# Input normalisations on GpSimd, new positions in the order of work, and two down products in halves around the router's chain

**Trace summary.** How to read it: one execution, slowest core, us unless ns; L and a number is a source line. 1 busy time by engine, 2 the same in 40 slices (tenths; PEclk the granted TensorE clock), 3 DMA queues, 4 the chain that set the end, 5 groups by cost and what they waited for, 6 DMA issues and landing times. The chain is left out here.

```text
span 239.7 us, 3419 instructions; the slowest of 8 cores (236.6 to 239.7 us)
## 1 busy us (share of the span) xinstructions
PE 221.1 (92%) x1209; PEld 150.2 (63%) x1209; DVE 122.7 (51%) x207; ACT 110.1 (46%) x192; POOL 135.7 (57%) x124
## 2 busy tenths in 40 slices
PE   8969999998999919899999899999999999999994
PEld 2425544543553414358777688888888888888883
DVE  2798786866768780454179154431441243134304
ACT  3687786874689724530554233332433233333100
POOL 4225767974669954700465858566656755665220
PEclk9996799999999985999999999999999999999999
DMA  6366413475436000839997000000000000000004
GB/s 159 95 175 175 108 25 99 101 210 145 107 98 213 0 3 0 261 99 268 315 295 257 1 3 0 0 0 0 3 0 0 0 3 0 0 0 0 3 0 175
DMA packets 15624, 20.34 MB, mean 85 GB/s; under 512 B 2700, under 2 KB 8872, under 8 KB 15608
## 3 DMA queue, kind: packets, MB, share of 16 engines
q1 hardware_dynamic: 15608, 20.13, 28.9%
HBM read 13.68 MB, written 1.05 MB: 61 GB/s over the span
## 5 line engine op out<-in xcount | busy, mean ns | idle before, releaser
L672 DVE TENSOR_REDUCE negmax<-ps_s 128x1 fp32r<-128x512 f32 x64 | 42.2, 687 | 13.6 <-PE ps_s L849 13.0
L489 POOL TENSOR_TENSOR arena<-probs,arena 128x512 fp32r<-128x512 f32 x30 | 38.7, 1292 | 17.2 <-ACT arena L591 17.2
L591 ACT ACTIVATE arena<-probs 128x512 fp32r<-128x512 f32 x30 | 19.0, 634 | 55.6 <-PE ps_s L792 21.8
L561 ACT ACTIVATE probs<-ps_t 128x512 f32<-128x512 f32 x64 | 36.6, 595 | 16.6 <-PE ps_t L870 16.1
L849 PE MATMUL ps_s<-arena 96*128 96x512 f32 x64 | 32.2, 504 | 3.6 <-DVE negmax L672 2.2
L494 POOL TENSOR_TENSOR arena<-hv,arena 128x512 fp32r<-128x512 f32 x16 | 21.2, 1323 | 24.5 <-DVE arena L777 24.5
L471 POOL TENSOR_TENSOR sdn_raw<-probs 128x512 f32<-128x512 f32 x16 | 20.4, 1273 | 17.7 <-ACT probs L561 16.4
L870 PE MATMUL ps_t<-arena 97*128 97x512 f32 x64 | 28.3, 444 | 1.1 <-ACT arena L553 0.7
L849 PEld LDWEIGHTS ps_s<-arena 96*128 96x128 f32 x64 | 12.9, 202 | 18.1 <-issue 8.3
L790 PE MATMUL ps_t<-xt,arena 128*128 128x512 f32 (+1 forms) x64 | 23.6, 369 | 0.5 <-ACT hv L610 0.5
L790 PE MATMUL ps_s<-xt,arena 128*128 128x512 f32 (+1 forms) x64 | 23.4, 365 | 0.1
(11 more groups left out here) (158 smaller groups left out, 410.3 us busy)
## 6 DMA issues: line engine op xcount, KB each, us to landing
arena<-arena SPq DMA_DIRECT2D x82, 64.0 KB, 2.0
probs<-in_L_ffn_Wgate SPq DMA_DIRECT2D x5, 512.0 KB, 10.6
probs<-in_L_ffn_Wup SPq DMA_DIRECT2D x5, 512.0 KB, 11.6
probs<-in_L_ffn_Wdown SPq DMA_DIRECT2D x5, 512.0 KB, 12.0
xa<-in_x SPq DMA_DIRECT2D x4, 256.0 KB, 2.9
ct<-in_ctx SPq DMA_DIRECT2D x4, 256.0 KB, 4.3
sup_raw<-in_L_ffn_Ws_up SPq DMA_DIRECT2D x1, 1024.0 KB, 8.3
sdn_raw<-in_L_ffn_Ws_down SPq DMA_DIRECT2D x1, 1024.0 KB, 7.8
```

Source lines behind the costliest of these rows:

```text
L489: gp.tensor_tensor(shaped(w_slot(u)[:, 1, :], src), src, shaped(w_slot(u)[:, 0, :], src).bitcast(F32), ALU.subtract).then_inc(wlo_rdy, 1)
L561: nc.scalar.activation(probs[:, g % 2, h % HG, c, :], ps_t[c % 2][:], ACT.Exp).then_inc(t_free, 1)
L591: nc.scalar.activation(shaped(w_slot(u)[:, 0, :], src), src, ACT.Copy).then_inc(whi_rdy, 1)
L672: v.tensor_reduce(negmax[:, h % 2, c:c + 1], ps_s[c % 2][:], axis=AX.X, op=ALU.max, negate=True)\
```

**Timings so far.**

| what | value |
|---|---|
| median of 3 runs | 241.5 us (240.87 to 241.6) |
| time of the profiled execution | 241.5 us |
| span of the slowest core in the profile | 239.7 us (cores 236.6 to 239.7) |
| TensorE matmuls busy | 221.1 us (92% of the span), 1209 matmuls |
| VectorE busy | 122.7 us (51%) |
| ScalarE busy | 110.1 us (46%) |
| GpSimd busy | 135.7 us (57%) |
| mean granted TensorE clock by core | 0.969 to 0.986 |

**Computes.**

```
xn = layernorm(x)
q, k, v = xn, ctx, ctx, each cut into 8 heads of 32 rows       # per sequence
p = softmax(q.T @ k / sqrt(32))                                # 512 x 512 for each head
x = x + tanh(g_xattn) * (p @ v.T, back to rows x columns)
f = layernorm(x)
gate = f @ Wg + bg                                             # 8 scores per token
w = softmax over the top 6 of 8 scores, kept for experts 0..5
h_e = silu(f @ Wgate[e] + bgate[e]) * (f @ Wup[e] + bup[e])    # 6 routed experts, hidden 256
routed = sum_e w_e * (h_e @ Wdown[e] + bdown[e])
shared = silu(f @ Ws_up + bs_up) @ Ws_down + bs_down           # hidden 512
out = x + tanh(g_ffn) * (routed + shared)
```

**Patch.** The normalisations of groups 1 to 3 of `x` (`prep`) move from VectorE to GpSimd, and so do the low parts of the second to fourth stacked heads (`stack`). The first head's stack is now made by ScalarE and VectorE alone, with no DMA. The positions of many pieces are new, with 35 dummy matmuls at the start in place of 28. In the expert block the first two down products are cut into two halves by tokens (`downA`, `downB`), put around `route3` and `wbc`; the product of the router's weights with the down biases, four matmuls, goes from the first down product into the fourth. The amount of arithmetic stays the same but for the dummy matmuls.

```diff
-TAILS = ((1, 0, 2, 2, 9, 12, 7, 9, 11, 12, 17, 19, 20, 21),
-         (1, 0, 3, 6, 8, 12, 3, 3, 10, 14, 18, 22, 28, 28),
-         (1, 5, 3, 6, 11, 11, 5, 5, 13, 14, 19, 21, 23, 25),
-         (3, 0, 5, 0, 1, 7, 5, 9, 12, 17, 18, 19, 19, 22))
-VALS_AT = (2, 23, 35, 64)
-STAT_AT = (10, 26)
-PREP_AT = (1, 24, 31)
-STACKS = (32, 3, 5, 6)
+TAILS = ((2, 0, 2, 4, 4, 10, 4, 11, 12, 14, 16, 18, 19, 22),
+         (2, 2, 2, 4, 7, 13, 4, 11, 13, 14, 16, 23, 31, 32),
+         (1, 1, 3, 2, 5, 16, 7, 9, 10, 16, 16, 27, 28, 30),
+         (1, 1, 2, 6, 14, 17, 6, 11, 15, 17, 22, 22, 22, 22))
+VALS_AT = (0, 29, 55, 60)
+STAT_AT = (8, 28)
+PREP_AT = (0, 24, 34)
+STACKS = (31, 4, 6, 8)
...
-SPLITS = (54, 54, 56, 57, 61, 65)
-UP_FILL = (85, 92, 84, 83)
-WARM = 28
-FILLS = (0, 0, 1, 3, 3, 5, 5, 6, 8, 11, 13, 15, 17, 24)
+SPLITS = (55, 56, 56, 58, 64, 81)
+UP_FILL = (88, 93, 89, 92)
+WARM = 35
+FILLS = (33, 4, 4, 3, 32, 30, 0, 11, 77, 28, 12, 6, 14, 21, 146, 149, 228, 215, 207, 205, 214, 199)
...
+HEAD = [("upG", 0), ("upG", 1), ("upU", 1), ("downA", 0), ("route3",), ("downA", 1), ("wbc", 0), ("downB", 0),
+        ("upU", 0), ("evR", 0), ("downB", 1), ("evR", 1), ("down", 2)]
+WITH_BIAS = 3
...
-    ffn += [("upG", 0), ("upG", 1), ("route3",), ("upU", 1), ("wbc", 0), ("down", 0),
-            ("upU", 0), ("evR", 0), ("down", 1), ("evR", 1), ("down", 2)]
+    ffn += HEAD
...
 # GpSimd
                 elif kind == "prep":
...
                     if g > 0:
+                        if g == 2:
+                            pool.wait_ge(stk0[HG - 1], N_ENGINE[HG - 1])
+                            pool.wait_ge(low_rdy, HG - 1)
+                        elif g == 3:
+                            pool.wait_ge(q_rdy, 2)
+                        pool.wait_ge(ln1_rs, g + 1)
+                        gp.tensor_scalar(normed(g)[:], xa[:, g, :], mv1[:, 0:1], rs1[:], ALU.subtract, ALU.mult)\
+                            .then_inc(qn_rdy, 1)
...
+                elif kind == "stack" and piece[1] > 0:
...
+                    gp.tensor_tensor(qst[0][HR:2 * HR, j, :], qn[rows, :], prep[0][rows, QH, :].bitcast(F32), ALU.subtract)\
+                        .then_inc(low_rdy, 1)
+                    pool.wait_ge(low_rdy, j)
...
 # VectorE
-                elif kind == "prep":
-                    g = piece[1]
...
-                    dve.wait_ge(ln1_rs, g + 1)
-                    v.tensor_scalar(normed(g)[:], xa[:, g, :], mv1[:, 0:1], rs1[:], ALU.subtract, ALU.mult).then_inc(qn_rdy, 1)
...
+                elif kind == "prep" and piece[1] == 0:
...
+                    dve.wait_ge(ln1_rs, 1)
+                    v.tensor_scalar(qn[:], xa[:, 0, :], mv1[:, 0:1], rs1[:], ALU.subtract, ALU.mult).then_inc(qn_rdy, 1)
...
 # TensorE
-                elif kind == "down":
+                elif kind in ("down", "downA", "downB"):
...
-                    for t in range(G):
+                    for t in {"down": range(G), "downA": range(G // 2), "downB": range(G // 2, G)}[kind]:
...
-                        if e == 0:
-                            mm(ps_o[t][:], wst[:, tok], bds[:], start=True, stop=False)
+                        if e == WITH_BIAS:
+                            mm(ps_o[t][:], wst[:, tok], bds[:], start=False, stop=False)
                         ins = split_product(ps_o[t][:], lambda a: h_slot(e)[:, a, tok], lambda a: w_slot(u)[:, a, :],
-                                            False, e == NEV - 1)
+                                            e == 0, e == NEV - 1)
```

More of the change, by code:

```diff
@@ L56 @@
 PRESUM = 1
-TAILS = ((1, 0, 2, 2, 9, 12, 7, 9, 11, 12, 17, 19, 20, 21),
[3 rows of a table removed]
-VALS_AT = (2, 23, 35, 64)
-STAT_AT = (10, 26)
-PREP_AT = (1, 24, 31)
-STACKS = (32, 3, 5, 6)
[L66 to L69, removed]
-SPLITS = (54, 54, 56, 57, 61, 65)
-UP_FILL = (85, 92, 84, 83)
-WARM = 28
-FILLS = (0, 0, 1, 3, 3, 5, 5, 6, 8, 11, 13, 15, 17, 24)
-ROWS_AT = (4, 5)
-SMALL_LD = 8
-SUP_LD = 11
+TAILS = ((2, 0, 2, 4, 4, 10, 4, 11, 12, 14, 16, 18, 19, 22),
[3 rows of a table added]
+VALS_AT = (0, 29, 55, 60)
+STAT_AT = (8, 28)
+PREP_AT = (0, 24, 34)
+STACKS = (31, 4, 6, 8)
+SMALL = 27
+BIAS = 51
+ZERO = 77
+DERIVE = 87
+SPLITS = (55, 56, 56, 58, 64, 81)
+UP_FILL = (88, 93, 89, 92)
+WARM = 35
+FILLS = (33, 4, 4, 3, 32, 30, 0, 11, 77, 28, 12, 6, 14, 21, 146, 149, 228, 215, 207, 205, 214, 199)
+ROWS_AT = (4, 4)
+SMALL_LD = 7
+SUP_LD = 4
 EXP_LD = 16
+HEAD = [("upG", 0), ("upG", 1), ("upU", 1), ("downA", 0), ("route3",), ("downA", 1), ("wbc", 0), ("downB", 0),
+        ("upU", 0), ("evR", 0), ("downB", 1), ("evR", 1), ("down", 2)]
+WITH_BIAS = 3
 def plan():
@@ L132, in plan @@
     ffn += [("down", e) for e in range(NRC + 1, NEV)]
-    used = 0
+    users = [("down", x[1]) if x[0] == "downA" else x for x in ffn if x[0] in ("upG", "upU", "down", "downA", "upS")]
+    done, freed = set(), 0
     for x in ffn:
         seq.append(x)
[L137 to L140, removed]
+        done.add(("down", x[1]) if x[0] == "downB" else x)
+        while freed < len(users) and users[freed] in done:
+            u = freed + len(W_RING)
+            freed += 1
+            if u < len(users):
                 seq.append(("split", u))
@@ L161, in __init__ @@
         self.up = {x: n for n, x in enumerate(ups)}
-        users = [x for x in self.seq if x[0] in ("upG", "upU", "down") or (x[0] == "upS" and x[2] == 1)]
+        users = [("down", x[1]) if x[0] == "downA" else x for x in self.seq
+                 if x[0] in ("upG", "upU", "down", "downA") or (x[0] == "upS" and x[2] == 1)]
         self.unit = {x: u for u, x in enumerate(users)}
@@ L268, in build @@
         stk0 = [sem(f"stk0_{j}") for j in range(HG)]
+        low_rdy = sem("low_rdy")
         stk_dma = [sem(f"stk_dma{j}") for j in range(HG)]
@@ L286, in build @@
         N_SMALL = 10
-        N_ENGINE = [5] + [3] * (HG - 1)
-        N_DMA = [1] + [3] * (HG - 1)
+        N_ENGINE = [6] + [2] * (HG - 1)
+        N_DMA = [0] + [3] * (HG - 1)
         def exp_raw(e):
@@ L347, in _ @@
             sp.wait_ge(k0_rdy, 1)
-            for j in range(HG):
+            for j in range(1, HG):
                 rows = slice(HR * j, HR * j + HR)
@@ L351, in _ @@
                     .then_inc(stk_dma[j], 16)
[L352 to L357, removed]
+                sp.dma_start(kst[0][HR:2 * HR, j, :].bitcast(F32), prep[0][rows, KH, :].bitcast(F32))\
+                    .then_inc(stk_dma[j], 16)
+                sp.wait_ge(qh_rdy, 1)
+                sp.dma_start(qst[0][2 * HR:STACK, j, :].bitcast(F32), prep[0][rows, QH, :].bitcast(F32))\
+                    .then_inc(stk_dma[j], 16)
             def restack(g, j):
@@ L443, in _ @@
             ev = 0
+            before = (consts, 1)
             for piece in seq:
@@ L455, in _ @@
                             .then_inc(k_rdy, 1)
+                        before = (k_rdy, g)
                 elif kind == "prep":
@@ L459, in _ @@
                     if g > 0:
+                        if g == 2:
[6 more added lines that the diff above has]
+                            .then_inc(qn_rdy, 1)
                         pool.wait_ge(qh_rdy, g + 1)
                         gp.tensor_tensor(to[:, QL, :], normed(g)[:], to[:, QH, :].bitcast(F32), ALU.subtract).then_inc(q_rdy, 1)
+                        before = (q_rdy, g)
+                elif kind == "stack" and piece[1] > 0:
+                    j = piece[1]
+                    rows = slice(HR * j, HR * j + HR)
+                    pool.wait_ge(*before)
+                    pool.wait_ge(qh_rdy, 1)
+                    gp.tensor_tensor(qst[0][HR:2 * HR, j, :], qn[rows, :], prep[0][rows, QH, :].bitcast(F32), ALU.subtract)\
+                        .then_inc(low_rdy, 1)
+                    pool.wait_ge(low_rdy, j)
                 elif kind == "presum":
@@ L476, in _ @@
                             .then_inc(pre_done, 1)
+                    before = (pre_done, h * (NC - 2) + c)
                 elif kind == "resid" and piece[1] < G - 1:
@@ L520, in _ @@
                     if j > 0:
[L521 to L524, removed]
+                        for dst, src in ((kst, ct[rows, 0, :]), (qst, qn[rows, :])):
+                            nc.scalar.activation(dst[0][0:HR, j, :], src, ACT.Copy).then_inc(stk0[j], 1)
                 elif kind == "init":
@@ L536, in _ @@
                     g = piece[1]
+                    if g == 0:
+                        act.wait_ge(k0_rdy, 1)
+                        nc.scalar.activation(kst[0][2 * HR:STACK, 0, :], prep[0][0:HR, KL, :].bitcast(F32), ACT.Copy)\
+                            .then_inc(stk0[0], 1)
                     act.wait_ge(qn_rdy, g + 1)
+                    if g == 0:
+                        for q in (0, 2):
+                            nc.scalar.activation(qst[0][HR * q:HR * q + HR, 0, :], qn[0:HR, :], ACT.Copy).then_inc(stk0[0], 1)
                     nc.scalar.activation(prep[g % 2][:, QH, :], normed(g)[:], ACT.Copy).then_inc(qh_rdy, 1)
@@ L645, in _ @@
                     dve.wait_ge(ld_x[g], 16)
```

(38 more changed lines are left out.)

**Effect.** Run time went down by 1.4%.

The changed kernel takes 237.86 us (237.77 to 238.21, 4 runs) against 241.55 us for the kernel before in the same session: a ratio of 0.9859, 95% interval 0.9835 to 0.9883. It is 3.7 us faster. The span of the slowest core went from 239.7 to 236.0 us, that of the median core from 238.0 to 235.5 us, so about a third of the gain is that the cores lie closer together (234.4 to 236.0 us).

A forecast was written before the change was run, and what follows sets the result against it. TensorE, busy for 92% of the span, was taken to bound the kernel. The terms 4 + 1 + 0.7 - 1.5 + 1 gave about 5 us of gain, so 236.5 us was predicted, between 232.5 and 240.8.

The forecast's parts named there:

- The stall late in the attention: Group 1's second normalisation on VectorE ends after 2 to 3 us, not 6.83: 4 us back, plus 1 us of clock.
- The rival: GpSimd still holds up a VectorE normalisation for 6 us, plus the start's 3 us: near 243.5 us; slower given 0.12.
- The step that failed in part: Late in the attention: GpSimd's gap after two sums frees VectorE's normalisation, 4 us back and 1 us of clock.
- The start: Second head waits for GpSimd's normalisation and low parts: 1.5 us lost; fuller start gains 1 us of clock, 20 to 30 us.
- The seven dummy matmuls: At the kernel's start, seven more dummy matmuls cost up to 2.2 us, from 8.66 us for 28.
- The router's chain: Half of a down product fills TensorE's wait of 1.16 us in the router's chain: 0.5 to 1 us back.
- The bias product: In the expert block, the bias product only changes place; no term in the sum.

**Why the prediction came out as it did.**

The main cause of the 3.7 us is that a stall late in the attention is gone: some 6 us were gained there, and a slower start took back some 2.6 us. Before the change GpSimd ran the fifth of its six first weight splits in a row of six operations without a gap. VectorE's second normalisation of group 1, 0.55 us long elsewhere, took 6.83 us beside them; TensorE then idled 4.82 us, and the clock that it was granted from 90 to 100 us was 0.75. In the kernel before, moving this one split from slot 61 to slot 64 is enough to end the stall: the operation took 3.15 us, and the median span of a core fell from 237.6 to 232.15 us (on the die of that chip that kept its clock). With all six new slots alone the kernel took 235.56 us against 241.04 us. With the six old slots put back into the changed kernel it took 240.8 us, so nothing of the gain was left; there the fifth split alone was not tried, and the time was lost in another way, as said below.

- **The stall late in the attention, predicted at 4 us of idle time and 1 us of clock, by moving the fifth split behind VectorE's operation.** Right for the kernel before, in mechanism and about in size: the six splits' new slots alone gave 5.5 us. In the changed kernel the traces show some 6 us between 75 and 106 us, once 1 us of matmuls with the values, which it does earlier, is taken off. The operation was to end after 2 to 3 us; it took 1.29 us, since only one GpSimd operation ran on beside it. That the other new positions had a part in this is shown by the old slots in the changed kernel, where it took 1.10 us. The rival, a VectorE normalisation still held up for 6 us, did not come: 1.29 us is the longest of the four second ones on the slowest core.
- **What holds the operation.** VectorE's operation ends 0.28 to 0.29 us after the first GpSimd operation that is not followed at once by another: at 87.62 us after one that ended at 87.33 us (before), 87.11 after 86.83 us (the change), 82.65 after 82.37 us (new slots alone). A gap of 0.14 us was enough in the last two. With the old slots in the changed kernel the gap is listed as 0.01 us only, VectorE ended at 86.29 after 86.00 us, and the GpSimd operation behind lasted 1.40 us in place of 1.27 us. The Trainium skill's page "SBUF — State Buffer", section "Who interferes with whom", states that a VectorE `tensor_scalar` can run in a mode that takes a pair of ports shared with GpSimd, as an exclusive lock for a whole instruction, and that the other side blocks. The traces agree with the blocking; here VectorE waited for six GpSimd operations to end and not for one. That the operation ran in this mode no trace shows.
- **The step that failed in part: one cause for both kernels.** The prediction put the whole gain at this place down to VectorE's operation being held up by GpSimd. In the changed kernel with the old slots of the splits the operation lasted only 1.10 us, and yet 2.9 us were lost. There the split's copy on ScalarE stands among the exponentials, and TensorE is busy for 3.02 of the 4 us from 84 us (3.53 us in the changed kernel). Between 80 and 106 us seven of eight cores are granted a lower clock for a while, two in the changed kernel. Most of the loss goes with this clock: the one core that kept it has a span of 236.0 us, the others 237.0 to 239.2 us. But that core idled as long in the same 4 us (busy for 3.00), so what tipped the clock stays open.
- **The start, predicted as 1.5 us lost and 1 us of clock gained back: the loss mis-sized, and the sign of the clock wrong.** At the first head's shift the changed kernel was 2.8 us late. By the fourteenth head's it was 3.6 us late, of which 1 us is work done earlier. GpSimd's normalisation lasts 2.08 us (VectorE took 0.55 us). With the copy of its high part and two low parts behind it, it held the second head until 17.20 us; before, that head started at 14.34 us. TensorE idled 3.16 us. From 20 to 30 us the granted clock was 0.51, close to the lower of its two levels (1.2 of 2.4 GHz), where it had been 0.67. From 18 to 34 us it was 0.63 to 0.75 over the eight cores, and 0.79 to 1.00 before. Moving that normalisation behind the stacks of two heads brought the second head to 13.03 us, the clock from 18 to 34 us to 0.69 to 0.89, with as many dummy matmuls, and the median span from 235.6 to 233.1 us. Moving it back to VectorE brought the second head to 14.96 us.
- **The seven dummy matmuls, predicted at up to 2.2 us.** The 35 ended at 11.20 us and the 28 before at 9.85 us, 1.35 us apart. They were not what the second head waited for: with 35 of them it started at 13.03 us once GpSimd made its low parts first. What they cost at the end is not shown, as fewer of them were not tried.
- **The router's chain, predicted at 0.5 to 1 us by a half of a down product in its wait: too high.** The wait before the router's weights are spread went from 1.16 to 0.95 us only: VectorE's three operations that bring the weights to their layout start after the transposes that the half product put off. By that point 12 matmuls of the two halves have been done early (0.23 us each, 2.7 us). Counted with them it comes 133.02 - 132.03 + 2.7 = 3.7 us ahead of before. The first product of the expert block comes 3.35 us ahead, so the halves brought about 0.35 us.
- **The bias product, moved from the first to the fourth down product: no difference**, as forecast. From the router's wait to the end it is 106.7 us before; after, it is 104.0 us and the 2.7 us of the early halves, the same sum.

The sum of 5 us was too high by 1.3 us. The stall's gain was some 6 us where 5 were counted, the start's loss some 2.6 us where 0.5 was counted, and the router's chain brought 0.35 us where 0.7 were counted. That the total came so close owes something to two errors of opposite sign.

**What to carry to other kernels.**

When one short VectorE operation is many times its usual length, look at what GpSimd does beside it: moving one of GpSimd's pieces three slots later, so that its row had a gap of 0.14 us, was worth some 5.5 us here. Before work is moved to an engine to relieve another, take its duration there from a row, and look at what that engine makes next and who waits for it. When a change bundles many constants, try the ones that the trace singles out alone: here the six slots of the splits took 235.56 us by themselves, and the bundle 237.86 us.

**What the runs showed of the hardware.**

- GpSimd's `TENSOR_SCALAR` with two per-partition operands took 2.08 us on 128x512 float32, its `TENSOR_TENSOR` of the same size 1.27 us. The Trainium skill's "GPSIMD Engine Reference", section "Engine selection", says that on GpSimd a one-input operation is roughly at line rate and a two-input one about half as fast as VectorE's; here the two-input one agrees, as VectorE's `TENSOR_TENSOR` took 0.69 us, but the one-input operation was the slower of the two on GpSimd, and the measurement decides.
- A 32x512 `TENSOR_TENSOR` on GpSimd took 1.26 us, the same as one of 128x512 (1.27 us): here a quarter of the rows saved nothing.
- VectorE's normalisation waited for a row of GpSimd operations until one was not followed at once by the next. It took 0.55 us with none beside it, 1.09 to 1.48 us with one, 3.15 to 3.20 us with three, 4.95 us with four and 6.83 to 6.88 us with six (the one under way at its start counted).
